# Attention of a macaron layer: double buffers for phases, cosines and envelopes, roots gathered behind the last sine, epsilon sums on four column groups

### What does this kernel compute?

```python
z = causal_conv(x @ in_proj_w, conv_w) + conv_b          # 4 taps, per channel
x_val, x_gate, s_raw = z[:, :D], silu(z[:, D:2*D]), z[:, -K:]   # D = 128, K = 32 groups of H = 4
p_w = exp(clip(score_scale * s_raw, -20, 20)) * time_weight
phi = x_val[..., None] * theta                           # M = 4 angles a channel
poly = w[0] + w[1] * x5 - w[2] * x5**2
num_re, num_im, den = cumsum([p_w*poly*cos(phi), p_w*poly*sin(phi), p_w], axis=tokens)
re, im = num_re / max(den, 1e-4), num_im / max(den, 1e-4)
rs = rsqrt((sum(re**2) + sum(im**2)) / (2*H*M) + 1e-5)
y = re*rs*norm_scale[:H*M] @ W_re + im*rs*norm_scale[H*M:] @ W_im
return (y * x_gate) @ out_proj_w
```

### Which lines change?

Reduced phases, cosines and envelopes have two buffers each, used by even and odd chunks (partly in tiles idle at that time). Cosine, reduction and product with the envelope go in halves of two planes. ScalarE loads the table of the gate's function once ahead of the first cosine, and the one for roots once, behind the last sine; roots, rescaling and outputs of chunks 0, 1 and 2 move behind it. The epsilon term is added by four products of 128 columns on four column groups, in place of one of 512 on the first. Row statistics of chunks 0 and 1 are finished together. The engines' queues are ordered anew:

```diff
+        vb_of = lambda c: xn[:, :, :].rearrange("p n d -> p (n d)").rearrange("p (m t) -> p m t", m=M) if c % 2 else vb
-        cs = sb("cs", [P, M, CH])
+        cs = sb("cs", [P, 2, M, CH])
-        g_sb = w1_now[:, 2, 0:CH]
+        g_of = lambda c: w1_now[:, 2 - c % 2, 0:CH]
-        sums_inv = sb("sums_inv", [P, P])
+        sums_inv = sb("sums_inv", [P, NG, P])
-        rs = rows[:, 0:2, :, :].rearrange("p r i (k h) -> p (r i) k h", h=H)
+        rs_of = lambda c: rows[:, 2 * c:2 * c + 2, :, :].rearrange("p r i (k h) -> p (r i) k h", h=H)
+        p_val = (p_a, p_d)
+        p_rs = (p_a, p_c)
+        p_out = (p_d, p_b, p_d, p_y)
...
             def real(c):
-                pool.wait_ge(cos_ready, c + 2)
                 pool.wait_ge(g_ready, c + 1)
-                times_envelope(cs, cs).then_inc(re_ready, 1)
+                for h in range(2):
+                    pool.wait_ge(cos_ready, 2 * c + h + 1)
+                    half = cs[:, c % 2, 2 * h:2 * h + 2, :]
+                    times_envelope(c, half, half).then_inc(re_ready, 1)
...
             polynomial(0)
+            polynomial(1)
             imag(0)
-            polynomial(1)
-            for c in range(1, NG):
-                if c + 1 < NG:
-                    phases(c + 1)
-                if 2 <= c < NG - 1:
-                    polynomial(c + 1)
-                real(c)
-                if c == 1:
-                    polynomial(2)
-                imag(c)
+            phases(2)
+            real(1)
+            polynomial(2)
+            imag(1)
+            phases(3)
+            real(2)
+            polynomial(3)
+            imag(2)
+            real(3)
+            imag(3)
...
+            def cosine(c, h):
+                half = cs[:, c % 2, 2 * h:2 * h + 2, :]
+                act.wait_ge(r_ready, 2 * h + 2 if c == 0 else M + 2 * (c - 1) + h + 1)
+                if c >= 2:
+                    act.wait_ge(re_sums, M * (c - 1))
+                nc.scalar.activation(half, vb_of(c)[:, 2 * h:2 * h + 2, :], ACT.Abs).then_inc(abs_ready, 1)
+                act.wait_ge(abs_ready, 2 * c + h + 1)
+                nc.scalar.activation(half, half, ACT.Sin, scale=-TWO_PI, bias=half_pi[:, :]).then_inc(cos_ready, 1)
...
+            real_squares(0)
+            den_squares()
+            round_phase(2)
+            imag_squares(0)
             gates(1)
-            cosine(1)
-            sine(1)
-            den_squares()
-            imag_squares(0)
-            values(NG - 1)
-            round_phase(2)
-            for c in range(1, NG):
-                folded_squares(c - 1)
-                if 2 <= c < NG - 1:
-                    round_phase(c + 1)
-                root_table(c)
-                if c == NG - 1:
-                    group_roots(0, slice(0, GT))
-                expand_rs(c - 1)
-                if c + 1 < NG:
-                    trig_table(c)
-                    cosine(c + 1)
-                    gates(c + 1)
-                else:
-                    normalise_group(0)
-                real_squares(c)
-                imag_squares(c)
-                if c + 1 < NG:
-                    sine(c + 1)
+            values(3)
+            folded_squares(0)
+            cosine(2, 0)
+            cosine(2, 1)
+            sine(2)
+            real_squares(1)
+            round_phase(3)
+            imag_squares(1)
+            gates(2)
+            folded_squares(1)
+            cosine(3, 0)
+            cosine(3, 1)
+            sine(3)
+            real_squares(2)
+            imag_squares(2)
+            gates(3)
+            root_table()
+            expand_rs(0)
+            expand_rs(1)
+            folded_squares(2)
+            real_squares(3)
+            imag_squares(3, M // 2)
+            expand_rs(2)
+            folded_squares(3)
+            expand_rs(3)
+            group_roots(0, slice(0, 2 * GT))
+            normalise_group(0)
+            normalise_group(1)
...
+            def real_parts(c):
...
+                rows_c = slice(K * c, K * (c + 1))
+                for j in range(M):
+                    mm(p_m[K * j:K * (j + 1), P * j:P * (j + 1)], ident[rows_c, rows_c], den[rows_c, P * j:P * (j + 1)], start=False, stop=False)
...
+            real_heads(0, (2, 3))
+            project_values(3)
+            weights(2)
+            imag_heads(0)
+            real_heads(1)
+            real_parts(0)
+            imag_parts(0)
+            project_gates(2)
+            square_sums(0)
+            weights(3)
+            imag_heads(1)
+            real_heads(2)
+            real_parts(1)
+            imag_parts(1)
+            project_gates(3)
+            square_sums(1)
+            imag_heads(2)
+            real_parts(2)
+            imag_parts(2)
+            spread_rs(0)
+            spread_rs(1)
+            real_heads(3, (0, 1))
+            square_sums(2)
+            real_heads(3, (2, 3))
+            real_parts(3)
+            imag_heads(3, (0, 1))
+            imag_parts(3)
+            imag_heads(3, (2,))
+            square_sums(3)
+            imag_heads(3, (3,))
+            spread_rs(2)
+            outputs(0)
+            outputs(1)
+            spread_rs(3)
+            outputs(2)
+            outputs(3)
...
+            real_sums(2)
+            reduce_phase(3)
+            envelope(3)
+            gate_heads(1)
+            imag_sums(2)
+            invert_sums(1)
+            real_sums(3)
+            gate_heads(2)
+            scale_heads(0)
+            scale_heads(1)
+            imag_sums(3, (0, 1))
+            invert_sums(2)
+            imag_sums(3, (2, 3))
+            gate_heads(3)
+            scale_heads(2)
+            invert_sums(3)
+            attend(0)
+            group_stats(0)
+            attend(1)
+            group_stats(1)
+            scale_heads(3)
+            attend(2)
+            invert_variances(0, 2 * GT)
+            shifts(0, 0, 2 * GT)
+            group_stats(2)
+            attend(3)
+            group_stats(3)
```

More of the change, by code:

```diff
@@ L179, in build @@
         sq = sb("sq", [P, 2 * M, CH])
-        sums_inv = sb("sums_inv", [P, P])
-        parts = sb("parts", [P, CH])
-        rs = rows[:, 0:2, :, :].rearrange("p r i (k h) -> p (r i) k h", h=H)
+        sums_inv = sb("sums_inv", [P, NG, P])
+        parts = rows[:, 6:8, :, :].rearrange("p r i d -> p (r i d)")
+        rs_of = lambda c: rows[:, 2 * c:2 * c + 2, :, :].rearrange("p r i (k h) -> p (r i) k h", h=H)
         ln1 = sb("ln1", [P, 5])
@@ L648, in first_phases @@
                                          bias=thb_sb[:, m:m + 1]).then_inc(ua_ready, 1)
[L650 to L655, removed]
+            def cosine(c, h):
[5 more added lines that the diff above has]
+                act.wait_ge(abs_ready, 2 * c + h + 1)
                 nc.scalar.activation(half, half, ACT.Sin, scale=-TWO_PI, bias=half_pi[:, :]).then_inc(cos_ready, 1)
-            def first_sine():
-                act.wait_ge(r_ready, M)
-                nc.scalar.activation(sn[:, :, :], vb[:, :, :], ACT.Sin, scale=-TWO_PI).then_inc(sin_ready, 1)
             def round_phase(c):
                 act.wait_ge(ua_ready, sum(ACT_M[:c + 1]))
[L664 to L672, removed]
+                if c >= 2:
+                    act.wait_ge(sin_ready, c - 1)
+                nc.scalar.activation(vb_of(c)[:, :, :], ub[:, :, :], ACT.Identity, bias=round_c[:, :]).then_inc(v_ready, 1)
             def sine(c):
+                act.wait_ge(r_ready, M + 2 * c)
                 act.wait_ge(im_ready, c)
-                nc.scalar.activation(sn[:, :, :], vb[:, :, :], ACT.Sin, scale=-TWO_PI).then_inc(sin_ready, 1)
+                nc.scalar.activation(sn[:, :, :], vb_of(c)[:, :, :], ACT.Sin, scale=-TWO_PI).then_inc(sin_ready, 1)
             def den_squares():
@@ L686, in real_squares, with imag_squares @@
                 nc.scalar.activation(sq[:, 0:M, :], num[:, 0:M, :], ACT.Square).then_inc(sq_ready, 1)
-            def imag_squares(c):
-                act.wait_ge(im_sums, M * (c + 1))
-                nc.scalar.activation(sq[:, M:2 * M, :], num[:, M:2 * M, :], ACT.Square).then_inc(sq_ready, 1)
+            def imag_squares(c, n=M):
+                for m in range(0, M, n):
+                    act.wait_ge(im_sums, M * c + m + n)
+                    nc.scalar.activation(sq[:, M + m:M + m + n, :], num[:, M + m:M + m + n, :], ACT.Square).then_inc(sq_ready, 1)
             def folded_squares(c):
@@ L711, in _ @@
             first_phases(2)
+            gate_table()
+            cosine(0, 0)
+            values(1)
+            cosine(0, 1)
             gates(0)
[L713 to L716, removed]
+            sine(0)
             phases(1)
             round_phase(1)
+            values(2)
+            cosine(1, 0)
+            cosine(1, 1)
+            sine(1)
             real_squares(0)
-            values(2)
+            den_squares()
@@ L753, in _ @@
-            normalise_group(NG - 2)
+            group_roots(1, slice(2 * GT, NT))
+            normalise_group(2)
```

(188 more changed lines are left out.)

54 lines of the change are left out of this document (20 added, 34 removed).

### What does the profiler show before the change?

The page is one execution under the profiler, slowest core; times in us unless marked ns, Lnnn a source line. Parts: engine busy times, 40 slices in busy tenths (PEclk is TensorE's granted clock), DMA queues, the critical chain, the costliest instruction groups (busy, mean ns, idle before and its releaser), DMA issues.

```text
span 274.5 us, 4302 instructions
## 1 busy us (share of the span) xinstructions
PE 230.1 (84%) x1302; PEld 153.0 (56%) x1302; DVE 203.8 (74%) x569; ACT 132.8 (48%) x193; POOL 126.5 (46%) x138
## 2 busy tenths in 40 slices
PE   4958299999944897999999998695796899999950
PEld 1423299999941542343344433334672489999950
DVE  3859278999986879966695999963628568999950
ACT  2501233544503659989589989722330134445300
POOL 8363776155560020499848625400000477455550
PEclk9988689999985898999999999978565999999995
DMA  6899533011115000000000000110250133210110
GB/s 182 238 354 364 221 103 104 8 43 38 35 36 161 0 0 2 0 0 0 0 2 0 0 0 1 38 41 1 76 152 1 41 97 99 77 41 29 42 38 10
DMA packets 19349, 18.36 MB, mean 67 GB/s; under 512 B 2944, under 2 KB 16512, under 8 KB 19200
## 3 DMA queue, kind: packets, MB, share of 16 engines
q1 hardware_dynamic: 16768, 11.80, 13.8%
q0 software_dynamic: 2560, 6.30, 7.4%
HBM read 11.80 MB, written 6.29 MB: 66 GB/s over the span
## 4 chain that ended last, share of the span: by engine, by line
PE 56%; DVE 16%; SPq 7%; DMA 7%; issue 6%; POOL 4%; ACT 2%; POOLq 0%; DVEq 0%; ACTq 0%
PE p_a L838 9%; PE p_b L838 7%; PE p_y L847 7%; PE p_m L847 7%; PE p_a L887 6%; PE p_b L766 3%; DMA rows<-pairs,tok_i 3%; DVE num L1306 3%; PE p_x L950 3%; PE p_y L950 3%; SPq L354 2%; PE p_a L796 2%; DVE num L1314 2%; POOL cs L469 2%; DMA pairs<-xr 2%
## 5 line engine op out<-in xcount | busy, mean ns | idle before, releaser
L596 ACT COPY w_now<-w_sb 128x644 f32 x46 | 33.4, 731 | 23.9 <-DVE rows L1182 12.3
L766 PE MATMUL p_b<-ones_b 128*128 128x512 bf16 x100 | 32.3, 493 | 10.5 <-DMA xr<-x_rows 6.8
L432 POOL DMA_INDIRECT rows<-pairs,tok_i x32 | 32.8, 1024 | 16.7 <-issue 9.2
L1173 DVE TENSOR_SCALAR hT<-p_a,w_now 128x128 f32<-128x128 f32 x96 | 27.0, 345 | 13.3 <-PE p_a L838 12.7
L838 PE MATMUL p_a<-imb,w_now 128*128 x192 | 26.9, 284 | 0.2
L766 PEld LDWEIGHTS p_b<-ones_b 128*128 128x128 bf16 x100 | 11.7, 122 | 27.0 <-issue 14.6
L847 PE MATMUL p_y<-w_sb,hT 128*128 x192 | 25.7, 277 | 0.8 <-DVE hT L1173 0.8
L1173 DVE TENSOR_SCALAR hT<-p_b,w_now 128x128 f32<-128x128 f32 x88 | 24.8, 345 | 1.0 <-PE p_b L838 0.2
L469 POOL TENSOR_TENSOR imb<-rows,w_now 128x2048 f32<-128x2048 f32 x4 | 18.5, 4614 | 14.8 <-DVE cs L1280 10.0
L838 PEld LDWEIGHTS p_a<-imb,w_now 128*128 128x128 f32 x192 | 24.1, 197 | 1.1 <-issue 0.6
L438 POOL DMA_INDIRECT x_rows<-rows,tok_i x16 | 16.0, 1000 | 18.8 <-DVE rows L1190 18.5
(11 more groups left out here) (222 smaller groups left out, 433.8 us busy)
## 6 DMA issues: line engine op xcount, KB each, us to landing
w_sb<-in_w SPq DMA_DIRECT2D x2, 2048.0 KB, 9.6
pairs<-xn SPq DMA_DIRECT2D x8, 256.0 KB, 3.7
pairs<-xr SPq DMA_DIRECT2D x8, 256.0 KB, 3.7
xr<-in_x SPq DMA_DIRECT2D x4, 256.0 KB, 4.0
xr<-x_rows SPq DMA_DIRECT2D x4, 256.0 KB, 3.6
cw_sb<-in_conv_w SPq DMA_DIRECT2D x1, 512.0 KB, 4.1
w_sb<-in_b SPq DMA_DIRECT2D x1, 512.0 KB, 9.1
rows<-pairs,tok_i POOLq DMA_INDIRECT x32, 2.8
```

The lines of the kernel that those rows point to most:

```text
L432: g_.indirect_dma_start(out=rows[:, b, :, :].rearrange("p i d -> p (i d)"), out_offset=None, in_=pairs[:, :], in_offset=bass.IndirectOffse ...
L596: nc.scalar.copy(w1_now[:, i % 3, :], w1_sb[:, bass.ds(e, 1), :].rearrange("p a h -> p (a h)")).then_inc(w1_ready, 1)
L766: mm(p_b[:, :], ones_b[:, :], ones, start=True, stop=True)
L1173: last = ts(hT[:, i % 2, P * j:P * (j + 1)], p_h[i % 2][:, P * j:P * (j + 1)], w1_now[:, i % 3, HID + j:HID + j + 1], 0.0, ALU.add, ALU.max)
```

### What were the times without the change?

| what | value |
|---|---|
| median of 3 runs (lowest to highest) | 276.31 us (275.43 to 279.3) |
| profiled execution: time, span | 276.23 us, 274.5 us |
| mean granted TensorE clock | 0.901 of full speed |
| busy: TensorE, VectorE, ScalarE, GpSimd | 230.1, 203.8, 132.8, 126.5 us |
| GpSimd product cosine with envelope (L469), one | 4.550 us, 3 of them |
| GpSimd product sine with envelope (L469), one | 4.614 us, 4 of them |
| VectorE sums on cosine planes (L1306), one plane | 1.261 us, 12 of them |

### What was expected?

No single engine bounded the attention, a loop through four engines; TensorE would be the limit left, 15.2 us a chunk. 276.3 - 5.4 (periods) - 4 (earlier first sums) + 1.4 (late outputs) = 268.3 us, range 262.5 to 275.5.

### What happened to the run time?

The kernel now needs 2.7% less time.

| what | before | after |
|---|---|---|
| median (lowest to highest), 4 runs each | 276.16 us (275.43 to 279.3) | 268.27 us (267.26 to 270.27) |
| ratio, 95% interval | | 0.9725 (0.9679 to 0.9771) |
| profiled execution: time, span | 276.23, 274.5 us | 270.27, 268.5 us |
| mean granted TensorE clock | 0.901 | 0.921 |
| busy: TensorE, VectorE, ScalarE, GpSimd | 230.1, 203.8, 132.8, 126.5 us | 227.3, 204.7, 124.7, 126.4 us |

The account below looks back on a forecast made before the run.

Parts of the forecast that it names:

- Switches leave the loop: Attention loop: switches of ScalarE's table are taken out, each costing 1,283 ns; a chunk has up to three.
- Second buffers let one chunk run beside the sums of the one before: Attention loop: second buffers let cosines, phases and envelopes of one chunk run beside the previous chunk's sums; no separate size.
- the sums wait for half a product: Attention loop: VectorE's real sums wait for half of GpSimd's envelope product, not a whole one; earlier waits 2.63 and 2.78 us.
- TensorE is the limit that is left: Attention loop: TensorE's heads, gates, squares, epsilon, envelope weights and folded sums are what limits it, 15.2 us per chunk.
- Periods: VectorE's real sums of chunks 1 to 3: periods of 18 and 15 us, 33 in place of 38.35, saving 5.4 us.
- First real sums: Start of attention's real sums: about 4 us earlier, through GpSimd's polynomial before the first sine's product and handing over halves.
- Late roots and outputs: Behind the last sine and the sums: rescaling and outputs of three chunks move there, about 1.4 us more.
- The opposite outcome: TensorE's next-chunk heads precede squares, cosine waits, periods stay 19 us; with later work added, 282 us; slower given 0.10.
- The 6 us more behind the last sums: Part of the slower case: outputs, residuals and row statistics packed behind the last sums add 6 us.

### Why was the prediction right in its time, and wrong in its limit?

The forecast was 268.3 us, and 268.27 us was measured. The attention gained in two places. VectorE's sums on the cosine planes follow each other in periods of 16.87 and 16.87 us where they were 20.17 and 18.18, 4.6 us less. And the first of these sums starts 30.4 us behind the value projection in place of 33.4, 3.0 us less.

The main cause of the shorter periods is that ScalarE no longer stands between the copy of the folded squares and the next chunk's cosine, for two table switches and a root, in an order of the queues in which nothing else is waited for there: 0.48 us in place of 5.83 us before (134.81 to 140.64 us):

```profile
134.81 0.59 ACT L697 COPY parts<-p_m 128x512 f32<-128x512 f32 x1 [2.94 <-PE p_m L926]
...
140.64 1.91 ACT L670 ACTIVATE cs<-vb 128x2048 f32<-128x2048 f32 x1
```

With nothing but two switches put back there, in each of two chunks, the changed kernel took 275.92 us, 7.65 us more, and the first period grew by 3.01 us, the whole length of the switches. With the roots and their inversion put back as well it took 276.91 us. Both are back at the time of the kernel before, but not because every gain was undone: the earlier start stayed, and the periods grew beyond the old ones (19.88 and 21.87 us with the switches), 2.0 us of it in a stretch in which TensorE ran near its lower clock level.

Point by point:

- Switches leave the loop, 1,283 ns each: right, and it is the step that carried the periods. But a switch costs its length only where nothing else is waited for. In the old order, with the switches left out (the root replaced by a copy), the first period stayed at 20.19 us: the phases' reduction stood behind the inversion in VectorE's queue, GpSimd's phases and polynomial behind the reduction, and GpSimd came to its product 0.97 us after the cosine was done. In the old second period VectorE had work for 17.94 of 18.18 us, 2.9 us of it a residual and row statistics ahead of the sums, which the change moved behind them. The periods shrank by order and switches together.
- Second buffers let one chunk run beside the sums of the one before: wrong. With one buffer each in the same order it took 268.03 us, with both periods at 16.87 us. The trace had it: the cosine of chunk 2 starts at 135.1 us, and the sums that read the old buffer end at 131.0 us. That the sums wait for half a product was not tested alone; from the trace one can estimate 0.9 us a period, as a product of 4.55 us begun at the end of the whole cosine (139.46 us) would end at 144.01, and the sums start at 143.09.
- TensorE is the limit that is left, 15.2 us a chunk: this is the step that failed. The size was right, about 15.1 us of work in a period, but it does not close the loop. If it did, part of the 2.96 us of switches would have been absorbed; the first period grew by 3.01 us. What closes it is one row through three engines: copy, cosines, sine and squares on ScalarE (8.5 us), sums on VectorE (4.8 us), last head and squares on TensorE (about 3.5 us). TensorE's squares are in the row, so the epsilon products count there: as one product of 512 columns they made each period 0.48 us longer. TensorE has little room beside it: about 1.8 us of 16.87.
- Sizes. Periods: 18 and 15 us were allowed without a working, 16.87 twice measured, a saving of 4.6 us where 5.4 was said. First real sums: 4 us earlier forecast, 3.0 measured, the same in all five traces with the new order, the one with one buffer each among them. The reason given, GpSimd's polynomial and halves, is incomplete: ScalarE's cosine of chunk 1 also starts earlier (118.22 us in place of 121.34), as squares and a gate no longer stand ahead of it, and the sums' last wait, 1.38 us, was for ScalarE's squares. No run takes these apart. Late roots and outputs: 1.4 us more forecast, without a working; the stretch from the last real sums to the last sum grew by 0.6 us with one buffer each, and by 1.6 us in the changed kernel's own trace, where TensorE's granted clock was 0.85 in 160 to 167 us. From the last sum to the second feed-forward nothing or 0.6 us was added.
- The sum agrees by luck, more closely than its terms. In the trace with one buffer each the terms are 4.6 + 3.0 - 0.6 = 7.0 us where 5.4 + 4 - 1.4 = 8.0 was forecast; another 1.0 us of the 8.0 between the two traces lies ahead of the value projection, where the kernels do the same, and no run shows why.

The opposite outcome had the right chain at the wrong price: heads of the next chunk do stand ahead of the squares in TensorE's queue, and the cosine waits for both, but the row takes 16.87 us and not 19. The 6 us more behind the last sums did not come: hardly more work stands there, from the last sum to the second feed-forward 21.7 us of VectorE in place of 21.2, and with one buffer each 31.6 us of TensorE in place of 30.6.

Two things are open. How the gain divides between order and switches in the old order: that kernel took 273.02 us beside 277.27 us, but its trace shows only 1.2 us of it in the attention. And whether the row can be cut: the cosine stands behind the folded copy by ScalarE's queue alone and reads nothing of it, and no run puts it ahead.

### To carry to other kernels

Follow the row that closes one period from engine to engine, and check that each step starts where the one before ends; what stood in that row counted here whole or nearly so (3.01 us for switches of 2.96, 0.48 for 0.62 more of epsilon product), and second buffers beside it for nothing, whatever the busy shares say. Take table switches out of such a row by gathering the functions of one table behind the loop, and look whether the order alone already frees a buffer before a second one is paid for.

### What did the runs show of the hardware?

Cosine, sine and the gate's function ran behind one load: in the changed kernel none stands between the first cosine at 104.85 us and the load for the root at 162.32 us. Each load took 1.28 us; the Trainium skill, page "ScalarE: Activation LUTs", section "What ACT_TABLE_LOAD costs", gives the same 1283 ns. The drain of about 1380 ns that it adds to every switch did not show: two switches put back into the loop made the first period 3.01 us longer.

VectorE's reduction of phases, which reads two tiles of SBUF, stood still while GpSimd worked. In the changed kernel (GpSimd's product, and the two halves of the reduction in one line):

```profile
129.01 4.63 POOL L473 TENSOR_TENSOR imb<-rows,w_now 128x2048 f32<-128x2048 f32 x1
130.93 4.93 DVE L1304 SCALAR_TENSOR_TENSOR vb<-vb,ub 128x1024 f32<-128x1024 f32 x2
```

A half took 1.21 us at its fastest; here the first took 3.79 us and the second 1.21, and the two ended at 135.86 us, 2.22 us behind GpSimd's product (133.64). The sums, whose second full operand lies in PSUM, kept their 4.79 us beside GpSimd. The Trainium skill, page "SBUF — State Buffer", section "SBUF: two separate sides", has this as an exclusive lock for a whole instruction between GpSimd and a VectorE operation with two SBUF inputs; the trace agrees. Here it was hidden: the reduction's first half ended just ahead of the cosine.

A wait inside the loop was followed by slow products. With the two switches put back, TensorE was idle for 3.87 us, its granted clock over the next 6 us was 0.52, near 1.2 of its 2.4 GHz, and eight products took 6.55 us in place of 4.55. With the roots put back as well, the idle time there was 4.29 us, the clock over the next 6 us 0.72, and the same products took 5.39 us: the loss is no fixed one.
